# Transposes and gate logits taken from one product with [identity | gate weights]

### What does this kernel compute?

```python
def _more_forward(x, Wg, bg, W1, b1, W2, b2):
    b, s, h = x.shape
    cur = x
    for r in range(R):                       # R = 4 rounds
        flat = cur.reshape(-1, h)
        logits = flat @ Wg[r] + bg[r]        # E = 4 experts
        vals, idx = jax.lax.top_k(logits, TOPK)      # TOPK = 2
        w = jax.nn.softmax(vals, axis=-1)
        cw = jnp.sum(jax.nn.one_hot(idx, E, dtype=flat.dtype) * w[..., None], axis=1)
        hmid = jax.nn.gelu(jnp.einsum('nh,ehf->enf', flat, W1) + b1[:, None, :])
        y = jnp.einsum('enf,efh->enh', hmid, W2) + b2[:, None, :]
        out = jnp.einsum('ne,enh->nh', cw, y)
        cur = cur + out.reshape(b, s, h)
    return cur
...
xn = _layernorm(x, axis=-1)
x = x + attention(xn) + _more_forward(xn, Wg, bg, W1, b1, W2, b2)
```

### What was edited?

For the phases 0 to 5 the transposes ("P") and the logits of a state block become "R": for every pair of tiles, one product of the high part and one of the low part with the 136 columns [identity | gate weights high | gate weights low], summed in `spare`. A row in `rows` has its 128 features and eight partial logits side by side, and grows from 133 to 141 words; ScalarE copies 272 columns for a pair instead of 512 for a block. VectorE reads the partial logits from `rows` instead of PSUM. GpSimd puts the round's gate weights behind the identity. In the sorted phases the first incoming block "I" goes from step 46 to 47, the gate steps from (7, 8, 8, 10) to (8, 9, 10, 11), the first scan of attention from step 22 to 24. Some small tiles share memory with `ema` and `rank` to make room.

```diff
-RW = 133
-ID_COL = 128
-GATE_COL = 129
+LOGITS = 2 * E
+XL = P + LOGITS
+ID_COL = XL
+GATE_COL = XL + 1
+RW = XL + 1 + E
+PAIR_TILES = 2
...
-    "P": (43, 45, 51, 53), "P copy": (46, 48, 53, 57), "P split": (44, 46, 49, 55),
-    "P logits": (46, 51, 54, 57), "I": (46, 52, 55, 59), "I copy": (49, 55, 59, 62),
-    "I split": (47, 56, 59, 63), "G": 49, "G copy": 52, "ema": (22, 25, 27, 30, 34, 36), "ema tanh": 36,
+    "P": (42, 44, 51, 53), "P split": (44, 46, 49, 55), "R": (47, 48, 50, 51, 54, 55, 57, 58),
+    "R copy": (50, 51, 53, 54, 57, 58, 60, 61), "I": (47, 52, 56, 59), "I copy": (50, 55, 59, 62),
+    "I split": (49, 56, 59, 63), "G": 49, "G copy": 52, "ema": (24, 26, 28, 31, 34, 36), "ema tanh": 36,
+    "A": 39, "A add": 41, "gates": (8, 9, 10, 11), "tanh": 13, "weights": 15, "count": 16, "ranks": 15,
...
-    "first weights": (3, 11, 30), "G": (4, 12, 30, 38), "G copy": (6, 14, 34, 42), "P": (22, 35, 54, 64),
-    "P copy": (25, 40, 57, 67), "P split": (23, 36, 53, 68), "P logits": (26, 37, 57, 69),
-    "I": (55, 61, 59, 63), "I copy": (59, 64, 62, 66), "I split": (59, 63, 63, 67), "sorted G": 57,
-    "sorted G copy": 60, "gates": (24, 24, 26, 27), "tanh": 28, "weights": 28, "count": 28, "ranks": 27,
+    "first weights": (3, 11, 30), "G": (4, 12, 30, 38), "G copy": (6, 14, 34, 42), "P split": (23, 36, 53, 68),
+    "R": (26, 27, 37, 39, 57, 58, 69, 70), "R copy": (29, 30, 40, 42, 60, 61, 72, 73), "pick weights": 20,
+    "I": (55, 61, 59, 63), "I copy": (58, 64, 62, 66), "I split": (59, 63, 63, 67), "sorted G": 60,
+    "sorted G copy": 63, "gates": (24, 24, 26, 27), "tanh": 28, "weights": 28, "count": 28, "ranks": 27,
...
+                T_AT["R", _p, _k] = ph(_p, steps_of(_p)["R"][_k])
+                COPY_AT["R", _p, _k] = ph(_p, steps_of(_p)["R copy"][_k])
...
+        ident_wg = sb("ident_wg", [P, XL], F32R)
...
+            def pick_weights(r):
+
+                if r == 1:
+                    pool.tensor_copy(ident_wg[:, 0:P], ident[:])
+                else:
+                    pool.wait_ge(spare_full, T_TURN["R", 2 * r - 3, NT // PAIR_TILES - 1] + 1)
+                pool.tensor_copy(ident_wg[:, P:XL], wg_split[:, r].rearrange("p s e -> p (s e)").bitcast(F32)
+                                 ).then_inc(picked_wg, 1)
...
-                    dst = rows[g][:, tiles_of(b), 0:H]
-                    src = spare[:].rearrange("p (t h) -> p t h", h=H)
+                    tiles = tiles_at(name)
+                    dst = rows[g][:, tiles[0]:tiles[-1] + 1, 0:XL]
+                    src = spare[:, 0:len(tiles) * XL].rearrange("p (t w) -> p t w", w=XL)
...
-                    misc_written("gates", n)
+                    if key[0] == "N":
+                        misc_written("gates", n)
+                        by_hi, by_lo = (logit_ps[g][:, here, k, :] for k in range(2))
+                    else:
+                        dve.wait_ge(spare_free, T_TURN["R", key[1], NT // PAIR_TILES - 1] + 1)
+                        by_hi, by_lo = (rows[g][:, here, P + k * E:P + (k + 1) * E] for k in range(2))
                     bias = bg_bc[:, r:r + 1, :].broadcast_to([P, nt, E])
-                    dve.tensor_tensor(lg[:, here, :], logit_ps[g][:, here, 0, :], bias, ALU.add).then_inc(gate_step, 1)
+                    dve.tensor_tensor(lg[:, here, :], by_hi, bias, ALU.add).then_inc(gate_step, 1)
                     dve.wait_ge(gate_step, g0 + 1)
-                    dve.tensor_tensor(lg[:, here, :], logit_ps[g][:, here, 1, :], lg[:, here, :],
-                                      ALU.add).then_inc(logits_taken, 1)
+                    dve.tensor_tensor(lg[:, here, :], by_lo, lg[:, here, :], ALU.add).then_inc(logits_taken, 1)
...
+            def rows_and_logits(name):
+
+                p, k = name[1:]
+                g, r = PHASES[p]
+                pe.wait_ge(cur_ready, S_TURN["P", p, k * PAIR_TILES // TILES] + 1)
+                pe.wait_ge(picked_wg, r + 1)
+                for i, t in enumerate(tiles_at(name)):
+                    here = slice(t * P, (t + 1) * P)
+                    dst = spare[:, i * XL:(i + 1) * XL]
+                    pe.matmul(dst, cur_hi[g][:, here], ident_wg[:], start=True, stop=False)
+                    ins = pe.matmul(dst, cur_lo[g][:, here], ident_wg[:], start=False, stop=True)
+                ins.then_inc(spare_full, 1)
```

More of the change, by code:

```diff
@@ L123 @@
 SORTED = {
-    "P": (43, 45, 51, 53), "P copy": (46, 48, 53, 57), "P split": (44, 46, 49, 55),
-    "P logits": (46, 51, 54, 57), "I": (46, 52, 55, 59), "I copy": (49, 55, 59, 62),
-    "I split": (47, 56, 59, 63), "G": 49, "G copy": 52, "ema": (22, 25, 27, 30, 34, 36), "ema tanh": 36,
-    "A": 39, "A add": 41, "gates": (7, 8, 8, 10), "tanh": 13, "weights": 15, "count": 16, "ranks": 15,
+    "P": (42, 44, 51, 53), "P split": (44, 46, 49, 55), "R": (47, 48, 50, 51, 54, 55, 57, 58),
+    "R copy": (50, 51, 53, 54, 57, 58, 60, 61), "I": (47, 52, 56, 59), "I copy": (50, 55, 59, 62),
+    "I split": (49, 56, 59, 63), "G": 49, "G copy": 52, "ema": (24, 26, 28, 31, 34, 36), "ema tanh": 36,
+    "A": 39, "A add": 41, "gates": (8, 9, 10, 11), "tanh": 13, "weights": 15, "count": 16, "ranks": 15,
     "places": (17, 18), "pairs": (22, 22), "order": 23, "pick": 27, "jobs": 31, "table": 35,
@@ L144 @@
 LAST_PHASE = {
-    "P": (38, 41, 47), "P add": (41, 44, 50), "finish": (42, 45, 51), "idents": 1,
+    "P": (38, 40, 47), "P add": (39, 41, 49), "finish": (40, 42, 50), "idents": 1,
     "gather": (8, 10, 25, 27, 29, 30, 31, 32, 33, 34, 35, 36), "Q": (54, 55), "Q add": (57, 58),
@@ L168 @@
     for _b in range(NB):
-        T_AT["P", _p, _b] = ph(_p, steps_of(_p)["P"][_b])
         T_AT["I", _p + 1, _b] = ph(_p, steps_of(_p)["I"][_b])
@@ L173 @@
         if _p in FINAL_PHASES:
+            T_AT["P", _p, _b] = ph(_p, SORTED["P"][_b])
             ADD_AT["P", _p, _b] = ph(_p, BEFORE_LAST["P add"][_b])
         else:
-            COPY_AT["P", _p, _b] = ph(_p, steps_of(_p)["P copy"][_b])
             S_AT["P", _p, _b] = ph(_p, steps_of(_p)["P split"][_b])
-            L_AT["P", _p, _b] = ph(_p, steps_of(_p)["P logits"][_b])
+            for _k in range(_b * TILES // PAIR_TILES, (_b + 1) * TILES // PAIR_TILES):
+                T_AT["R", _p, _k] = ph(_p, steps_of(_p)["R"][_k])
+                COPY_AT["R", _p, _k] = ph(_p, steps_of(_p)["R copy"][_k])
     T_AT["G", _p + 1, 0] = ph(_p, steps_of(_p)["sorted G" if _p == 0 else "G"])
@@ L239 @@
 MISC = [(place, "logits", name) for name, place in L_AT.items()]
-MISC += [(gate.parts[0] - 1.5, "gates", n) for n, gate in enumerate(GATES)]
+MISC += [(gate.parts[0] - 1.5, "gates", n) for n, gate in enumerate(GATES) if gate.key[0] == "N"]
 for _p in SORT_GATE:
@@ L254 @@
 assert all(MISC.index(("logits", gate.key[:-1] + (gate.key[-1] + k,))) < MISC.index(("gates", n))
-           for n, gate in enumerate(GATES) for k in range(gate.nb))
+           for n, gate in enumerate(GATES) if gate.key[0] == "N" for k in range(gate.nb))
 JC = {"hi": (0, 18), "lo": (18, 36), "coef": (36, 54), "unit": (54, 57), "number": (57, 62)}
@@ L313, in ema_and_routed_ffn_kernel @@
         wg_split = sb("wg_split", [P, R, 2, E], F32R)
+        ident_wg = sb("ident_wg", [P, XL], F32R)
         bg_bc = sb("bg_bc", [P, R, E])
-        side = sb("side", [P, P])
+        ema = sb("ema", [P, T])
+        side = ema[:, 2 * P:3 * P]
         cols = sb("cols", [P, ROWS])
@@ L329, in ema_and_routed_ffn_kernel @@
         below = sb("below", [P, NT, E])
-        below_sel = sb("below_sel", [P, NT, E])
+        below_sel = rank
         gap = sb("gap", [P, NT])
@@ L337, in ema_and_routed_ffn_kernel @@
         so_far = sb("so_far", [P, CLASSES, NT], BF16)
-        restart = sb("restart", [P, CLASSES, NT])
+        restart = sb("restart", [P, CLASSES, NT], BF16)
         before_m = sb("before_m", [P, P], BF16)
@@ L353, in ema_and_routed_ffn_kernel @@
         number_m = sb("number_m", [BHE, BHE], BF16)
-        number_f = sb("number_f", [BHE, BHE])
+        number_f = ema[0:BHE, 3 * P:3 * P + BHE]
         in_a = sb("in_a", [BHE, 3, CLASSES])
@@ L364, in ema_and_routed_ffn_kernel @@
         lower = sb("lower", [P, E, E])
-        mv = sb("mv", [P, B * TILES, 2])
-        rstd = sb("rstd", [P, B * TILES])
-        minus_mean = sb("minus_mean", [P, B * TILES])
+        mv = ema[:, 0:2 * B * TILES].rearrange("p (t k) -> p t k", k=2)
+        rstd = ema[:, 2 * B * TILES:3 * B * TILES]
+        minus_mean = ema[:, 3 * B * TILES:4 * B * TILES]
         ema_in = sb("ema_in", [P, 4, N])
@@ L376, in ema_and_routed_ffn_kernel @@
         zeros = weighted[0:1, TR - 1, 0:HALF]
-        ema = sb("ema", [P, T])
         pre = sb("pre", [P, T])
@@ L434, in ema_and_routed_ffn_kernel @@
         wg_ready = sem("wg_ready")
+        picked_wg = sem("picked_wg")
         ema_tanh = sem("ema_tanh")
@@ L527, in tiles_at @@
                 return range((NB - 1) * TILES + name[2] * TILES // 2, (NB - 1) * TILES + (name[2] + 1) * TILES // 2)
+            if name[0] == "R":
```

(11 more changed lines are left out.)

### What does the profiler show before the change?

One profiled execution on the slowest core, in us unless ns is written; L12 is line 12 of the kernel. 1 busy time (PEld: TensorE's weight loads), 2 busy tenths in 40 slices (PEclk: granted clock), 3 DMA queues, 4 the chain that ended last, 5 costly groups with the idle time before them and its releaser, 6 DMA issues.

```text
span 627.2 us, 11133 instructions
## 1 busy us (share of the span) xinstructions
PE 592.1 (94%) x3284; PEld 493.7 (79%) x3284; DVE 476.5 (76%) x1080; ACT 508.6 (81%) x982; POOL 395.2 (63%) x400
## 2 busy tenths in 40 slices
PE   8889999999999999999999999999999989999991
PEld 7668887877888888888888888888888878678780
DVE  5997966699876998659876788669865886776681
ACT  4888788888897879878897889788887889788880
POOL 5757478452884468743885368644874468678665
PEclk9999999999999999999999999999999999999996
DMA  8311034766967789667966789676977698799951
GB/s 230 101 44 34 2 96 139 225 225 214 331 246 240 266 288 363 219 238 273 327 238 239 264 311 346 200 260 261 347 237 257 233 316 321 219 296 276 367 163 38
DMA packets 64793, 145.65 MB, mean 232 GB/s; under 512 B 8615, under 2 KB 33886, under 8 KB 60254
## 3 DMA queue, kind: packets, MB, share of 16 engines
q1 hardware_dynamic: 56836, 134.12, 60.9%
q0 software_dynamic: 7424, 10.56, 6.4%
q10 hardware_dynamic: 474, 0.28, 0.2%
HBM read 36.11 MB, written 12.09 MB: 77 GB/s over the span
## 4 chain that ended last, share of the span: by engine, by line
PE 61%; DVE 14%; POOL 11%; issue 5%; DMA 4%; ACT 2%; POOLq 0%; SPq 0%; DVEq 0%; ACTq 0%
PE y L1566 10%; PE z L1546 9%; PE y L1568 9%; PE y L1567 9%; PE z L1549 8%; PE z L1552 8%; POOL sorted_rows L842 5%; DVE h_lo L1365 4%; PE spare L1468 4%; POOL out_dram L863 3%; POOL state L828 2%; PE misc L1490 2%; PE misc L1489 1%; DMA rows<-in_L_ffn_W_dram 1%; DVE weighted L1286 1%
## 5 line engine op out<-in xcount | busy, mean ns | idle before, releaser
L1365 DVE TENSOR_TENSOR h_lo<-z,h_hi 128x512 fp32r<-128x512 f32 (+1 forms) x432 | 250.7, 592 | 80.9 <-ACT h_hi L1010 78.0
L1007 ACT ACTIVATE z<-z,w_job 128x512 f32<-128x512 f32 (+1 forms) x368 | 213.3, 580 | 58.2 <-PE z L1552 49.9
L1010 ACT CAST h_hi<-z 128x512 fp32r<-128x512 f32 (+1 forms) x432 | 221.8, 513 | 13.7
L828 POOL TENSOR_TENSOR state<-state,weighted 128x512 f32<-128x512 f32 (+1 forms) x90 | 107.1, 1190 | 95.6 <-DVE weighted L1286 94.6
L842 POOL DMA_INDIRECT sorted_rows<-rows,position_i x112 | 122.2, 1091 | 36.4 <-issue 19.6
L1566 PE MATMUL y<-h_hi,w_job 128*128 128x512 f32 (+1 forms) x368 | 131.7, 358 | 11.1 <-DVE h_lo L1365 10.7
L1546 PE MATMUL z<-cur_hi,w_job 128*128 128x512 f32 (+2 forms) x368 | 136.9, 372 | 0.7 <-DMA w_job<-w_all 0.6
L1549 PE MATMUL z<-cur_lo,w_job 128*128 128x512 f32 (+2 forms) x368 | 128.4, 349 | 0.0
L1552 PE MATMUL z<-cur_hi,w_job 128*128 128x512 f32 (+2 forms) x368 | 128.3, 349 | 0.0
L1567 PE MATMUL y<-h_lo,w_job 128*128 128x512 f32 (+1 forms) x368 | 128.2, 348 | 0.0
L1568 PE MATMUL y<-h_hi,w_job 128*128 128x512 f32 (+1 forms) x368 | 128.1, 348 | 0.0
(11 more groups left out here) (168 smaller groups left out, 764.6 us busy)
## 6 DMA issues: line engine op xcount, KB each, us to landing
w_job<-w_all SPq DMA_DIRECT2D x35, 1026.5 KB, 5.1
w_job<-w_all SPq DMA_DIRECT2D x57, 514.5 KB, 5.3
w_job<-w_all SPq DMA_DIRECT2D x57, 512.0 KB, 5.2
gate_bc<-gate_rows SPq DMA_DIRECT2D x71, 256.0 KB, 4.4
rows<-sorted_rows SPq DMA_DIRECT2D x28, 266.0 KB, 4.2
gate_bc<-gate_rows SPq DMA_DIRECT2D x37, 128.0 KB, 3.2
x_tok<-in_L_attn_x_dram SPq DMA_DIRECT2D x8, 256.0 KB, 5.5
out_dram<-x_tok SPq DMA_DIRECT2D x8, 256.0 KB, 5.8
```

The lines of the kernel that those rows point to most:

```text
L828: pool.tensor_tensor(state[job.g][:, cols_at], before, weighted[:, j % TR, 0:job.n], ALU.add).then_inc(added, 1)
L1007: nc.scalar.activation(zs, zs, ACT.Gelu_apprx_tanh, bias=bias).then_inc(gelu_done, 1)
L1010: nc.scalar.copy(h_hi[:, s % ZR, 0:job.n], zs).then_inc(hi_act, 1)
L1365: dve.tensor_tensor(h_lo[:, s % ZR, 0:job.n], zs, hs.bitcast(F32), ALU.subtract).then_inc(lo_done, 1)
```

### What were the times without the change?

| | before |
|---|---|
| time, median of 3 runs | 628.95 us |
| profiled execution, its own time | 628.98 us |
| its span | 627.2 us |
| TensorE (PE) busy | 592.1 us, 94% |
| ScalarE (ACT) busy | 508.6 us, 81% |
| VectorE (DVE) busy | 476.5 us, 76% |
| GpSimd (POOL) busy | 395.2 us, 63% |
| chain that ended last | PE 61%, DVE 14%, POOL 11% |
| granted TensorE clock, mean | 0.992 |

### Did it help?

The kernel now needs 2.2% more time.

The changed kernel takes 642.41 us (median of 9 runs, 638.74 to 645.89) against 628.54 us (10 runs, 627.71 to 631.12): ratio 1.0223, 95% interval 1.0197 to 1.0249. It is slower by 13.9 us.

What follows compares the result with a forecast made beforehand. The prediction took TensorE, busy 94% of the span, as the bound: 629 us, less 8 for the products, plus 2.5 for copy waits and 1 for extra hand-overs, about 624.5 us, range 619 to 642 us.

Steps and rivals of the forecast that it cites:

- the one on the moved block: First incoming block, just ahead of the first pair: the pair waits for ScalarE's copy, some 0.5 us in five phases, 2.5 us.
- The pace of the new product: 136-column products on TensorE at a phase's end: paced by the weight load, 0.115 us each, eight in 0.92 us.
- the rival: 136-column products paced like 512-column ones, 0.23 us: 0.6 us more a block, about 643 us; chance of slower 0.41.
- the prediction's own waits of 3.5 us: Added to the time: 2.5 us for the first pair's wait for ScalarE's copy, 1 us for extra hand-overs.
- The saving: TensorE's transposes and logits replaced by new products: 0.33 us less a block, 8 us in 24 blocks.
- TensorE sets the pace: Where the change acts, at a phase's end, products follow without a gap; TensorE is busy 94% of the span.

### Why was the prediction wrong?

**The main cause.** The change is slower because the split of the first incoming block moved from step 47 to step 49 in the six sorted phases that prepare another. On GpSimd this puts the block's low part behind the packing of the gates at step 48, which waits for all four blocks of rows from DRAM, and TensorE's first product of the next phase waits for the low part: 13.3 us in six waits, against none. With GpSimd's order alone put back (the packing one step later) the changed kernel took 628.74 us instead of 642.41 us; with the late split alone put into the old kernel, that took 640.13 us instead of 628.22 us. That this engine runs its queue strictly in order is what the Trainium skill says, "PSUM — Partial Sum Buffer", section "Engine vs sequencer instructions"; the timeline agrees, with a low part whose input was ready at about 332.3 us and that started at 334.76 us, behind a 0.29 us packing.

**The step that failed** is the one on the moved block. The prediction took the block's shift by one step as a wait of TensorE's first pair of tiles for ScalarE's copy, 0.5 us in five phases. This wait is real, 0.67 to 0.72 us, 3.4 us in all. But it followed the block only on TensorE and ScalarE. It did not follow it to VectorE and GpSimd, where the split moved by two steps and passed another instruction.

**The pace of the new product** was rightly forecast and the rival wrong. The prediction took 0.115 us for a product of 136 columns, from rows at 8 and 256 columns; it is 0.11 us. Its way to a slower kernel was a pace of 0.23 us, and a time of 643 us. The time came out near that for another reason, so the agreement says nothing for the rival. It is also wrong as a sum: 0.6 us in 24 blocks are 14 us and give 643 us alone, and with the prediction's own waits of 3.5 us it would be about 647 us. A load of 128 columns of weights takes about 107 ns, an estimate by the formula in the Trainium skill, "TensorE: Matmul & The Clock Gate", section "LDWEIGHTS (loading the stationary operand)". The start-to-start times of 0.11 us at 8 and at 136 columns agree with a pace set by the load.

**The saving** was put at 8 us, and TensorE's busy time fell by 8.2 us where the clock stayed full and the block was at its old steps. As time it was worth nothing: that kernel took 627.75 us, ratio 0.9999. The step "TensorE sets the pace" failed here. It was busy 94% of the span, but in each phase it met the sorted rows in a dead heat (0.4 us of wait in all). The rows come back some 31 us after the first scatter, and GpSimd alone needs 26.7 us of this for its 16 scatters and 6 additions. TensorE saves 1.3 us a phase, 0.7 us of it as the transposes of two blocks that the change moved behind the incoming block, and it then waited 1.3 to 1.4 us for the rows in each of five phases, 6.7 us in all. The way from the incoming block to the next first scatter grew as well, from 37.8 to 38.5 us in one phase; there the change has the gates one step later and ScalarE waits for them (14.0 us in the changed kernel, 0.8 us before), but no run changed this alone. With the last two scatters put ahead of an addition each, the wait for the rows went and the kernel took 625.41 us, 0.5% less than before. The same two scatters in the old kernel made it slower, 634.08 us instead of 628.36 us.

**What was left out: the clock.** In the profiled run three stretches ran at 1.2 GHz, an estimated 4.5 us, of which 2.9 us followed waits for the low part. Among the runs of the changed kernel 638.74 us goes with a mean clock of 0.991 and 645.89 us with 0.976; the kernel before was between 0.987 and 0.992 wherever it was recorded, and the changed one with GpSimd's order put back between 0.985 and 0.994. This is in part why the median is 13.9 us up though the profiled execution, with a clock of 0.986, is up only 10.6 us; but the median run of 642.41 us has 0.986 as well, so the clock is not all of it.

In the prediction's terms the sum for the profiled execution is 629.0, less 8.2 for the products, plus 15.2 for the waits and 4.5 for the clock: 640.5 us, and it took 639.6 us. The 15.2 us are 13.3 for the low part, 3.4 for the copy and 0.8 for that of another transpose, less 2.3 for smaller waits that changed. The prediction had 3.5 us in their place and nothing for the clock. The range, up to 642 us, was short of the median by 0.4 us, and the direction was wrong.

### What carries over to other kernels?

When a step of a tile's path is moved in a static schedule, follow the tile through the queue of every engine, and look at what each instruction is now behind. A cheap instruction that waits for the slowest transfer (here 0.29 us of packing that waits for four loads) must not stand ahead of one whose input is already there. A saving on the busiest engine counts only as far as nothing else arrives in a dead heat with it: look in each phase for the transfer that lands just in time, and at which work fills the time until then, before moving that work away.

### What did the runs show of the hardware?

An fp32r product of 136 columns goes out every 0.11 us, as one of 8 columns does, with 128 columns of weights loaded for each; 256 columns take 0.12 us and 512 take 0.23 us. So 128 identity columns beside 8 others were free in TensorE's time. ScalarE's copy of 272 columns takes 0.39 us against 0.59 us for 512, so two halves cost 0.19 us more than the whole.

In the changed kernel idle stretches of TensorE of 1.88, 1.96 and 4.64 us were each followed by products 0.43 us apart for 2.7 to 3.5 us. Others of 1.67 and 2.16 us in the same run were not. With GpSimd's order put back, a stretch of 1.79 us was followed by five products at full pace and only then by slow ones. A stretch cost an estimated 1.3 to 1.6 us in the changed kernel and 2.7 us in the one with two scatters earlier.

Issuing a scatter of 128 rows kept GpSimd busy for 0.98 us (median of 112), with rows of 133 words as with rows of 141.
